# Side work of an attention layer moved between the two score groups of a step

### Which function is being tuned?

```python
x = L0_attn_x
xn = _layernorm(x, axis=-1)
s = _L0_attn_ref(xn, Wq, bq, Wk, bk, Wv, bv, Wp, bp, level)   # 16 heads of 8 channels
    # q, k, v = heads(W, b); attn = softmax(q k^T * scale * (0.5 + 0.5 * level))
    # y = attn v; return y Wp^T + bp
g = _silu(_L0_ffn_ref(xn, w_gate, w_up, w_down))
    # h = silu(xn wg^T) * (xn wu^T), 384 wide; return h wd^T
x = x + s * g
```

### What does the change do?

The list `SIDE` is reordered: g0, u0, g1, u1 and v come in steps 0 to 4, where v was first, and `down` is complete in step 14 where it was in step 15. It is made in two halves of six matmuls, in steps 13 and 14. In steps 0 to 11 (`EARLY = 12`) PE does the step's side work between the first and the second score group, and the values of the step before at the end of the step. ScalarE and VectorE take the side work of these steps in the same step, at the place in the step where they took that of the step before. From step 12 on the order stays as it was; ScalarE and VectorE take an entry in the step after. Batch 0 keeps values, side work, second group in steps 0 and 5. The parts for max1 stand in front of step 4's first maximum.

```diff
--- before.py
+++ after.py
@@ -460,7 +460,8 @@
 
 
 
-        SIDE = ["v", "g0", "u0", "g1", "u1", "max1", "g2", "u2", "xnT", "proj", "q", "k", "max0", None, None, "down"]
+        SIDE = ["g0", "u0", "g1", "u1", "v", "max1", "g2", "u2", "xnT", "proj", "q", "k", "max0", None, "down", None]
+        EARLY = 12
         OF = {"xnT": 2, "q": 2, "k": 2, "proj": -1, "max1": 0}
 
         HEAD_SIDE = ["bias", "xnT", "q", "k", "v", "g0", "u0", "g1", "u1", "g2", "u2", "down", "max0", "xnT", "q", "k"]
@@ -883,18 +884,17 @@
                             _, group, t = max_group(s)
                             maximum(u, max_pairs(b, s, u), group, t)
 
-                    if s == SIDE.index("max1"):
+                    if s == SIDE.index("max1") - 1:
                         before = HEAD_SIDE.index("max0") + 1 if is_first(b) else side_of(b - 1, "max0") + 1
                         maxima_parts(2 * b + 1, 1, 2 * (STEPS * b + STEPS), before)
                     if s == SIDE.index("max0") and exists(b + 1):
                         maxima_parts(2 * b + 2, 0, 2 * (STEPS * b + STEPS + HALF), side_of(b, "max1") + 1)
                     pair_max(0)
 
-                    if s == 0 and not is_first(b):
-                        from_side("down", b, par, side(b, 0) - 1)
-                    elif s > 0 and has_side(b, s - 1):
-                        what = SIDE[s - 1]
-                        from_side(what, b + of(what), par if of(what) % 2 == 0 else 1 - par, side(b, s - 1))
+                    at = s if s < EARLY else s - 1
+                    if (s < EARLY or at >= EARLY) and has_side(b, at):
+                        what = SIDE[at]
+                        from_side(what, b + of(what), par if of(what) % 2 == 0 else 1 - par, side(b, at))
                     if s == 2 and exists(b + 2):
                         norm_stats(b + 2, b + 2, 0, (0, 1))
                     if s == 13 and not is_first(b):
@@ -1032,16 +1031,15 @@
             def wide(out, lhsT, rhs):
                 return pe.matmul(out, lhsT, rhs, start=True, stop=True)
 
-            def down(third):
-                for t, f in [(t, f) for t in range(TT) for f in range(FC)][TT * third:TT * third + TT]:
+            def down(half):
+                for t, f in [(t, f) for t in range(TT) for f in range(FC)][6 * half:6 * half + 6]:
                     last = pe.matmul(side_by_token[:, t, :], hT[:, f, 128 * t:128 * t + 128], wd[:, f, :], start=(f == 0), stop=(f == FC - 1))
                 return last
 
-            def begin_down(b, n, third):
-                if third == 0:
-                    wait(pe, side_free, n)
-                    pe.wait_ge(h_ready, FC * (b + 1))
-                down(third)
+            def begin_down(b, n):
+                wait(pe, side_free, n)
+                pe.wait_ge(h_ready, FC * (b + 1))
+                down(0)
 
             def keep_awake():
 
@@ -1072,7 +1070,7 @@
                     f = int(what[1])
                     last = wide(ps_side[:, :], (wg if what[0] == "g" else wu)[:, 128 * f:128 * f + 128], xnT[:, :])
                 elif what == "down":
-                    last = down(2)
+                    last = down(1)
                 elif what == "proj":
                     pe.wait_ge(yT_ready, b + 1)
                     for t in range(TT):
...
@@ -1199,40 +1196,51 @@
 
                     if s % HALF == 0:
                         pe.wait_ge(max_rows_loaded[s // HALF], 2 * 16 * (b + 1))
+                    def values():
+                        if s:
+                            weigh_values(b, par, s - 1)
+                        elif not is_first(b):
+                            weigh_values(b - 1, 1 - par, STEPS - 1)
+                        else:
+                            pe.wait_ge(side_free, side(0, 0))
+                            keep_awake()
+                            keep_awake()
+
                     def second_group():
                         score_for_exp(b, par, s, 2)
                         score_for_exp(b, par, s, 3)
                         pair_max(1)
 
+                    def side_work():
+                        if s == SIDE.index("down") - 1 and has_side(b, s + 1):
+                            begin_down(b + 1, side(b, s))
+                        elif has_side(b, s):
+                            what = SIDE[s]
+                            if what == "max1" and not exists(b + 1):
+                                pe.wait_ge(spec_copied, FT)
+                            if what == "max1" and is_first(b):
+                                wait(pe, side_free, side(b, s))
+                                keep_awake()
+                                keep_awake()
+                            to_side(what, b + of(what), par if of(what) % 2 == 0 else 1 - par, side(b, s))
+
                     score_for_exp(b, par, s, 0)
                     score_for_exp(b, par, s, 1)
                     pair_max(0)
-                    if s:
-                        weigh_values(b, par, s - 1)
-                    elif not is_first(b):
-                        weigh_values(b - 1, 1 - par, STEPS - 1)
+                    if is_first(b) and s in (0, SIDE.index("max1")):
+                        values()
+                        side_work()
+                        second_group()
+                    elif s < EARLY and has_side(b, s):
+                        side_work()
+                        second_group()
+                        values()
                     else:
-                        pe.wait_ge(side_free, side(0, 0))
-                        keep_awake()
-                        keep_awake()
-                    late = s == SIDE.index("max1") and is_first(b)
-                    if not late:
+                        values()
                         second_group()
-                    if s in (STEPS - 3, STEPS - 2) and has_side(b, STEPS - 1):
-                        begin_down(b + 1, side(b, STEPS - 1), s - (STEPS - 3))
-                    elif has_side(b, s):
-                        what = SIDE[s]
-                        if what == "max1" and not exists(b + 1):
-                            pe.wait_ge(spec_copied, FT)
-                        if what == "max1" and is_first(b):
-                            wait(pe, side_free, side(b, s))
-                            keep_awake()
-                            keep_awake()
-                        to_side(what, b + of(what), par if of(what) % 2 == 0 else 1 - par, side(b, s))
+                        side_work()
                     if not exists(b + 1):
                         instead_of_side(s)
-                    if late:
-                        second_group()
 
             one.engine = pe
             bodies(one)
```

More of the change, by code:

```diff
@@ L1183, in _ @@
                 if HEAD_SIDE[at] == "down":
-                    begin_down(0, at, 0)
-                    begin_down(0, at, 1)
+                    begin_down(0, at)
                 to_side(HEAD_SIDE[at], 1 if later else 0, 0, at)
```

### What did one profiled run look like?

How to read it: one execution, slowest core, us unless ns; L and a number is a source line. 1 busy time by engine, 2 the same in 40 slices (tenths; PEclk the granted TensorE clock), 3 DMA queues, 4 the chain that set the end, 5 groups by cost and what they waited for, 6 DMA issues and landing times. The chain is left out here.

```text
span 1527.6 us, 29402 instructions
## 1 busy us (share of the span) xinstructions
PE 1291.2 (85%) x8092; PEld 664.9 (44%) x8092; DVE 1011.7 (66%) x2343; ACT 855.0 (56%) x1661; POOL 555.4 (36%) x543
## 2 busy tenths in 40 slices
PE   5889999999999999999988999748885499999970
PEld 2433433433343343333332334224442488888760
DVE  1878888888888888888867886234443144445447
ACT  0277777777777777777766776212221244444432
POOL 2122333342242333334223224455555144444440
PEclk9999999999999999999999997668997699999995
DMA  6322203212212220321220332258773223222219
GB/s 222 96 100 104 100 31 108 106 55 69 106 55 73 103 95 32 110 106 54 69 107 16 110 92 61 77 207 284 250 242 123 63 77 92 78 67 65 61 56 330
DMA packets 116390, 162.27 MB, mean 106 GB/s; under 512 B 17873, under 2 KB 52369, under 8 KB 116050
## 3 DMA queue, kind: packets, MB, share of 16 engines
q1 hardware_dynamic: 103842, 137.73, 28.0%
q0 software_dynamic: 8448, 17.58, 3.3%
q10 hardware_dynamic: 4016, 6.05, 1.3%
HBM read 104.20 MB, written 49.77 MB: 101 GB/s over the span
## 5 line engine op out<-in xcount | busy, mean ns | idle before, releaser
L774 DVE TENSOR_REDUCE row_max<-ps_max 128x2 f32<-128x1024 f32 x512 | 620.6, 1221 | 151.8 <-PE ps_max L1033 149.8
L983 ACT ACTIVATE probs<-ps_exp 128x512 f32<-128x512 f32 x1024 | 559.4, 602 | 228.4 <-PE ps_exp L1033 212.3
L1033 PE MATMUL ps_exp<-q_op,k_op 32*128 32x512 f32 x1024 | 319.2, 503 | 7.4 <-ACT probs L983 6.8
L1033 PEld LDWEIGHTS ps_exp<-q_op,k_op 32*128 32x128 f32 x1024 | 139.3, 184 | 360.1 <-ACT probs L983 310.7
L1115 PE MATMUL ps_y<-probs,v_aug 128*32 128x512 f32 x2048 | 280.9, 618 | 4.5 <-issue 4.5
L1033 PE MATMUL ps_max<-k_op,q_op 32*128 32x512 f32 x1024 | 254.8, 498 | 2.8 <-DMA k_op<-k_parts_scratch 2.0
L1571 ACT ACTIVATE hidden<-ps_h,b 128x256 f32<-128x256 f32 x268 | 118.4, 473 | 161.0 <-PE ps_h L1545 154.5
L1614 POOL DMA_INDIRECT y_scratch<-result,goes_to x134 | 128.4, 958 | 158.1 <-DVE result L1599 137.2
L670 POOL TENSOR_TENSOR rstd<-var_eps,minus_half 128x4 f32<-128x4 f32 x32 | 32.8, 1026 | 321.0 <-DVE var_eps L769 321.0
L315 POOL DMA_INDIRECT sorted_scratch<-rows,place x120 | 116.5, 971 | 88.8 <-issue 32.0
L1552 PE MATMUL ps_o<-w,hidden 128*128 128x128 f32 x1072 | 132.0, 277 | 0.0
(11 more groups left out here) (185 smaller groups left out, 1496.8 us busy)
## 6 DMA issues: line engine op xcount, KB each, us to landing
q_op<-q_parts_scratch SPq DMA_DIRECT2D x16, 1024.0 KB, 5.7
k_op<-k_parts_scratch SPq DMA_DIRECT2D x16, 1024.0 KB, 8.6
q_op<-k_pad_scratch SPq DMA_DIRECT2D x15, 1024.0 KB
k_op<-k_pad_scratch SPq DMA_DIRECT2D x15, 1024.0 KB
unit_rows<-sorted_scratch SPq DMA_DIRECT2D x136, 66.0 KB
q_parts_scratch<-qk_split SPq DMA_DIRECT2D x16, 512.0 KB, 3.1
k_parts_scratch<-qk_split SPq DMA_DIRECT2D x16, 512.0 KB, 2.9
q_parts_scratch<-qk_split SPq DMA_DIRECT2D x16, 256.0 KB, 2.4
```

What stands on the lines that cost most here:

```text
L774: dve.tensor_reduce(row_max[group // 2][:, t, head:head + 2], ps_max[u][:, :, :], AX.X, ALU.max)\
L983: act.activation(probs[s % 2][:, i, :], ps_exp[i % 2][:, :], ACT.Exp).then_inc(exp_done, 1)
L1033: return pe.matmul(out, lhsT, rhs, start=True, stop=True)
```

### What were the times without the change?

| | us |
|---|---|
| median of 3 runs (1529.4 to 1535.38) | 1532.05 |
| the profiled execution | 1529.39 |
| its span, first to last instruction | 1527.6 |
| PE busy in the span | 1291.2 (85%) |
| VectorE busy | 1011.7 (66%) |
| ScalarE busy | 855.0 (56%) |
| POOL busy | 555.4 (36%) |
| row maxima, L774, 512 times | 620.6, 1.221 each |
| exponentials, L983, 1024 times | 559.4, 0.602 each |

### Faster or slower?

Run time went down by 1.2%.

The changed kernel took 1510.51 us (median of 4 runs, 1508.04 to 1516.75) beside 1530.72 us for the kernel before in the same timing: a ratio of 0.9877, with a 95% interval of 0.9853 to 0.9901. The predicted time was 1507 us, the range 1493 to 1529. The time came out as predicted; the next table shows that less of it than predicted comes from the steps.

A forecast was written before the change was run, and what follows sets the result against it. No engine is full; the chain between engines bounds layer 0's batches. Steps 0 to 11 at 39.2 us plus 13.55 make 52.8 a batch, 1.8 less; over 14 batches 25 us, so 1532 - 25 = 1507 us, range 1493 to 1529.

The forecast's parts named there:

- The waits: PE's side work waits for `silu_g` (31.1 us) and `gate` (9.3), some 3 us of 54.6 a batch; they go.
- the ring: Steps 0 to 11: second score, side work, evacuation, two exponentials, next second score; its length is taken as the step's.
- The ring's length, 3.28 us: For g and u steps: 0.49 + 1.12 + 0.04 + 0.48 + 1.10 + 0.05 us.
- the pause in front of side work: On PE, second score to side work: 0.49 us, or 0.43 as in front of the values.
- The hand-over: From the end of PE's side work to ScalarE's evacuation: 0.04 us, read from the head.
- The bounds: Pause and evacuation uncertain: twelve steps by -0.06 to +0.13 us, times 14 batches, 1497 to 1529 us.
- The other steps: Steps 0 to 11 besides g and u: q and k 3.36 each, v 3.73, proj 3.32, xnT 2.84, max1 2.94 us.
- the tail of 13.55: Steps 12 to 15, with `down` in halves at 13 and 14: 13.55 us, 0.9 more than 12.67.
- 14 x 1.8 = 25 us: Whole-kernel gain: a batch of 52.8 us, 1.8 less, counted over 14 full batches.
- VectorE held in step 4: Rival, chance 0.18: POOL's operations hold both parts of the maxima split; a batch loses 0.6 to 0.8 us, 1517 us.
- Slower by +0.25 a step: Rival, chance 0.08: a second pause of 0.25 us in each of twelve steps; batch 55.8 us, kernel 1549 us.
- Nothing gained: Rival, chance 0.08: the u waits end but every step becomes 3.4 us; about 1531 us.

The follow-up runs named there:

- Run 4: Changed kernel with EARLY = 0: PE's order and next-step hand-over as before the change, new list and halves of `down` kept; 1524.01 us, ratio 0.9947.
- run 7: Changed kernel with ScalarE evacuating each u twice, first into tanh_g, then into up; 1530.29 us, ratio 1.0002.
- run 3: Changed kernel with PE's first maxima pair ahead of scores 0 and 1 in steps with side work in front; 1495.83 us, ratio 0.9770.
- run 2: Changed kernel with ScalarE's other wait (h_ready, lo_ready, x1_ready, max_rows_loaded) in front of side_ready instead of behind it; 1507.68 us, ratio 0.9848.
- run 5: Changed kernel with both the first maxima pair ahead of the scores and ScalarE's other wait ahead of side_ready; 1488.07 us, ratio 0.9728.
- run 10: On top of run 5, `down` in thirds: two at the ends of steps 13 and 14, one before step 15's second scores; 1483.29 us, ratio 0.9651.
- run 8: Kernel before with only consumers moved: ScalarE's evacuation before the next step's first exponentials, VectorE's product before the first maximum; 1523.14 us, ratio 0.9956.
- run 11: Kernel of run 8 with the row maxima split one step earlier, in front of step 4's first maximum; 1500.00 us, ratio 0.9767.
- run 1: Changed kernel with two more batches (11 and 12) written out instead of run in the hardware loop; 1513.01 us, ratio 0.9874.

### Why was the prediction right, and where not?

**The waits.** Right: the waits for `silu_g` and `gate` went, and the ring took their place as the bound. Run 4 shows that the move takes away the wait for `silu_g` (the list alone that for `gate`), run 7 that the ring has no slack.

**The ring's length, 3.28 us.** Right for a written-out batch (3.22: the pause in front of side work is 0.43 and not 0.49, the lower end that the prediction gave), too short for a looped one (3.32 and 3.40). This is the mis-sized step. The hand-over was taken as 0.04 from the head, where waits compare with constants. The loop adds 0.10 us on PE in front of the pair (run 3; the 0.43 becomes 0.53) and, where ScalarE sets up a second wait behind the late one, 0.08 to 0.09 there (run 2); with both gone the loop has 3.22 (run 5). The bounds held +0.13 a step for another reason, an evacuation at its full 0.61; that did not happen (0.48 to 0.50 for each g and u).

**The other steps.** q at 3.49 (predicted 3.36) and max1 at 3.21 (2.94) hold the same error: run 2 took 0.08 from each, run 3 0.10 and 0.09. v came to 3.82 or 3.92 instead of 3.73; run 3 has it at 3.71, so what was missing is the pair's wait, 0.10 us in batch 14 and 0.10 or 0.20 in the loop. xnT, proj and the tail of 13.55 (measured 13.47) were right, and run 10 shows that the tail's loss was avoidable.

**The batch and the sum.** 53.77 instead of 52.8: a gain of 0.85 and not 1.8 a batch. 14 x 1.8 = 25 us was twice too much; the steps gave 12.5. The measured 20 and 17 us lie between, and what is over 12.5 comes from the parts that vary or stays open. So the nearness of 1507 to 1510.5 is in part luck; that the kernel is faster follows from the mechanism.

**VectorE held in step 4.** Did not happen: beside `rstd`, 4 values a partition, the parts took 0.18 and 0.19. That both can be held is real, in another place: beside products of 512 values a partition both were (run 8), and one step earlier neither (run 11). The Trainium skill (SBUF — State Buffer, section Who interferes with whom) says that the loser blocks for the whole instruction. That fits run 8, where each part ended just behind one of POOL's products (1.13 and 1.20 us instead of 0.18 and 0.19). It doesn't fit the subtraction beside `rstd`, which started 0.17 us into the 1.01 us that the trace gives `rstd` and still took 0.19: there the measurement decides, as far as that span can be trusted (spans on POOL are rough). The cast started before `rstd`, so it tests nothing.

**Slower by +0.25 a step** did not happen: the pause in front of side work is 0.43 in written-out code, as in front of the values, and the second scores start with no pause behind side work (349.16, and its modelled end is 349.22).

**Nothing gained** did not happen either. Its time was added up wrongly: steps of 3.4 us make 12 x 3.4 + 13.55 = 54.35 us a batch, which is 1528 us and not 1531.

### What carries over to other kernels?

When two engines wait for each other within a step, write the ring out term by term and look for what stands behind each late wait on either queue: a second wait that is set up there, as in the loop here, costs its set-up. Swapping the two is no gain everywhere; in the written-out batch it cost 0.06 us a step. Take each term from the same kind of code (loop or written out) as the place it is meant for. Check a steady-state gain by lengths of batches in the trace, since here the total varies by as much as the gain that one step gives.

### What did the runs show of the hardware that was not expected?

- A wait whose value is worked out in the hardware loop cost 0.08 to 0.10 us where its register work stood behind a wait that ended late; with that work moved in front the step was as short as written out (g and u, 3.22). These make up some 1.3 of the 1.6 us that the loop adds to a batch (1.42 us in run 5, less 0.11 at v, which written-out code gains too; runs 1, 2, 3, 5).
- The first batch behind the loop takes 54.8 to 64.9 us in the profiles here, where the next one takes 51.4 to 53.7, in every kernel, and moved with the loop's end in run 1.
- Stands of 1.02 to 1.05 us on PE in step 5 left the granted clock at 1.00 in six looped batches and were followed by 0.50 in the other six (run 8); the fall cost 1.3 or 2.8 us, up to nearly three times the stand.
